# Filler transposes for TensorE, input transfers in waves, and a new order of parts in a fused transformer block

**Profiler page.** One profiled execution on the slowest core, in us unless ns is written; L12 is line 12 of the kernel. 1 busy time (PEld: TensorE's weight loads), 2 busy tenths in 40 slices (PEclk: granted clock), 3 DMA queues, 4 the chain that ended last, 5 costly groups with the idle time before them and its releaser, 6 DMA issues. The chain is left out here.

```text
span 659.9 us, 18504 instructions
## 1 busy us (share of the span) xinstructions
PE 498.4 (76%) x6864; PEld 366.0 (55%) x6864; DVE 494.1 (75%) x1639; ACT 435.5 (66%) x1370; POOL 368.5 (56%) x380
## 2 busy tenths in 40 slices
PE   2886768687769697787888878888878589678863
PEld 1565537465456473565666647566565375456653
DVE  3248799998886959878688978897986966864442
ACT  3347657867757485687878676848667387486761
POOL 0000177777777777777724170777777777337700
PEclk9976878996958679797979798989987789678986
DMA  9011223111111111131304012211111111001100
GB/s 176 17 35 49 69 49 92 28 30 27 29 32 27 27 31 29 28 65 34 93 16 148 7 28 75 94 28 33 27 32 26 29 32 33 16 15 32 29 8 8
DMA packets 32808, 27.83 MB, mean 42 GB/s; under 512 B 16592, under 2 KB 22352, under 8 KB 32720
## 3 DMA queue, kind: packets, MB, share of 16 engines
q0 software_dynamic: 12032, 12.34, 9.4%
q1 hardware_dynamic: 18336, 12.80, 7.3%
q10 hardware_dynamic: 2352, 1.51, 1.1%
HBM read 24.93 MB, written 1.69 MB: 40 GB/s over the span
## 5 line engine op out<-in xcount | busy, mean ns | idle before, releaser
L583 POOL DMA_INDIRECT gath<-key_table,idxT x376 | 368.3, 980 | 257.4 <-issue 146.5
L1230 PE MATMUL ps_i<-kiT,qiT 128*128 128x512 f32 (+5 forms) x192 | 75.0, 511 | 11.7 <-ACT kiT L685 7.6
L780 ACT ACTIVATE pr<-sm,nmx 128x208 f32<-128x208 f32 x128 | 58.9, 462 | 25.5 <-DVE nmx L1088 24.8
L789 ACT ACTIVATE pr<-pr,rden 128x208 f32<-128x208 f32 x128 | 52.6, 459 | 17.9 <-DVE rden L1098 17.5
L1283 PE MATMUL ps_tk<-cst,gath 128*128 128x128 f32 x256 | 50.4, 331 | 11.3 <-ACT kT L761 10.5
L743 ACT COPY qT<-ps_i 64x256 f32<-64x256 f32 x128 | 46.7, 365 | 17.2 <-PE ps_i L1255 16.0
L1230 PEld LDWEIGHTS ps_i<-kiT,qiT 128*128 128x128 f32 x192 | 32.1, 201 | 41.8 <-ACT pos_s L702 17.5
L1316 PE MATMUL ps_ss<-keysT,qT 64*128 64x80 f32 x256 | 33.5, 341 | 21.5 <-DVE oT L1106 20.1
L702 ACT ACTIVATE pos_s<-ps_i 128x512 f32<-128x512 f32 (+5 forms) x96 | 41.6, 453 | 11.6 <-PE ps_i L1230 10.9
L1333 PE MATMUL ps_tp<-cst,pr 128*128 128x128 f32 x128 | 39.1, 326 | 12.9 <-ACT pr L789 12.7
L761 ACT COPY kT<-ps_tk 128x512 f32<-128x512 f32 x64 | 37.3, 583 | 16.8 <-PE ps_ss L1321 11.6
(11 more groups left out here) (155 smaller groups left out, 1245.8 us busy)
## 6 DMA issues: line engine op xcount, KB each, us to landing
early<-picks_scratch SPq DMA_DIRECT2D x8, 1024.0 KB
gath<-key_table,idxT POOLq DMA_INDIRECT x376, 2.5
gath<-key_table SPq DMA_DIRECT2D x8, 128.0 KB, 3.3
out<-xs SPq DMA_DIRECT2D x64, 16.0 KB
cst<-in_shape_constants ACTq DMA_DIRECT2D x1, 596.0 KB, 4.9
xs<-in_L_attn_x SPq DMA_DIRECT2D x4, 128.0 KB, 7.6
key_table<-rows SPq DMA_DIRECT2D x16, 32.0 KB
xs<-in_L_attn_x SPq DMA_DIRECT2D x4, 112.0 KB, 7.2
```

The source lines that it names most:

```text
L583: pool.indirect_dma_start(gath[:, n % RING, slot(g), :], None, table[0:(n + 1) * P, :], bass.IndirectOffsetOnAxis(ap=idxT[:, n % RING, g:g ...
L780: last = nc.scalar.activation(pr[:, k % 2, q, :], sm[:, k % 2, q, :], ACT.Exp, bias=nmx[:, k % 2, q:q + 1], scale=-1.0, accum_out=den[:, k ...
L789: last = nc.scalar.activation(pr[:, k % 2, q, :], pr[:, k % 2, q, :], ACT.Copy, scale=rden[:, k % 2, q:q + 1])
L1230: nc.tensor.matmul(ps_i[1 - e][:, 0:w], qiT[:, h, :], kiT[:, b, a:a + w], start=True, stop=True).then_inc(R["iscore"], 1)
```

**Old kernel.**

| what | before |
| --- | --- |
| time, median of 3 (us) | 660.66 |
| the profiled execution (us), and its span | 661.67, 659.9 |
| granted TensorE clock, mean | 0.847 |
| busy: PE / DVE / ACT / POOL | 76% / 75% / 66% / 56% |
| 128x128 transposes of `pr` on PE, mean of one (ns) | 326 |
| a gather on POOL: busy, then the pause to the next (us) | 0.94, 0.30 |

**Reference program.**

```python
x = x + 0.5 * ffn(layernorm(x))          # silu(gate) * up, hidden 384, int weights / 127
x = x + attn(layernorm(x))
x = x + 0.5 * ffn(layernorm(x))
# attn: an index score per query and key, 4 heads
I = einsum('bths,h->bts', relu(einsum('bthd,bsd->bths', x @ idx_wq, x @ idx_wk)), idx_w)
I = where(local, inf, I); I = where(causal, -inf, I)   # the last 64 keys are always taken
_, idx = top_k(I, 96)
key, value = (c_kv @ W_uk)[bi, idx], (c_kv @ W_uv)[bi, idx]   # gathered per query
key_r = rope((x @ W_kr)[bi, idx])
scores = (einsum(q_c, key_c) + einsum(q_r, key_r)) * scale    # 8 heads
out = softmax(scores) @ value @ W_out
```

**Change tried.** TensorE's order gets 99 new places, called `warm`. At each of them it runs between 1 and 40 transposes of the identity, 721 in all, into a PSUM bank that nobody reads at that time; `own_bank` chooses the bank. They wait for no semaphore, save the first of them for the identity itself. The input transfers are put on the two queues in another order: the identity goes first on ScalarE's queue, the second and third tile of x follow when the last feed-forward weight has landed, then come the attention weights and the constants, and the rest of x is issued only when the constants are in. All of the rest is a new order of parts on TensorE, ScalarE, VectorE and the queues; among others `products` stands before the first tile's `hid1` in TensorE's order instead of behind it, and the picks of most tiles have earlier places in VectorE's order. The parts themselves are as they were.

```diff
@@ TIMETABLE, "PE"
-        "latent": [(3,)],
-        "hid1": [(4, 17, 23, 34, 52, 76, 98, 160, 196, 227, 256, 299, 327, 374, 401, 440)],
-        "products": [(5,)],
...
+        "warm": [(0, 2, 4, 6, 8, 15, 17, 27, 29, 31, 34, 40, 43, 45, 48, 52, 54, 57, 61, 76, 79, 82, 99, 101, 121, 123, 125, 127, 129, 131, 133, 149, 166, 169, 171, 173, 175, 178, 181, 202, 204, 214, 216, 226, 228, 247, 251, 262, 300, 312, 323, 330, 347, 355, 359, 362, 367, 369, 394, 396, 399, 402, 406, 416, 422, 438, 444, 447, 451, 454, 466, 482, 486, 491, 493, 505, 526, 528, 530, 532, 534, 546, 562, 566, 570, 583, 594, 600, 610, 620, 630, 642, 644, 646, 650, 652, 654, 656, 658)],
...
+        "latent": [(7,)],
+        "products": [(9,)],
+        "hid1": [(10, 20, 36, 50, 72, 117, 155, 203, 240, 266, 314, 348, 398, 440, 484, 524)],
...
@@ TIMETABLE, "DVE"
...
-        "pick0": [(30, 52, 74, 103, 135, 168, 201, 240, 287, 331, 363, 404, 444, 486, 524, 569)],
-        "pick1": [(35, 54, 76, 105, 137, 172, 204, 242, 289, 333, 365, 406, 446, 488, 527, 573)],
-        "pick2": [(39, 56, 78, 109, 141, 176, 207, 250, 298, 346, 379, 409, 448, 491, 529, 583)],
-        "pick3": [(41, 58, 80, 115, 143, 178, 209, 252, 301, 348, 381, 411, 450, 493, 531, 585)],
...
+        "pick0": [(28, 51, 74, 92, 119, 163, 192, 238, 284, 328, 358, 394, 440, 481, 521, 559)],
+        "pick1": [(30, 53, 76, 94, 121, 165, 194, 240, 290, 331, 360, 396, 442, 483, 529, 563)],
+        "pick2": [(32, 55, 78, 96, 123, 167, 196, 242, 291, 333, 362, 398, 444, 485, 531, 565)],
+        "pick3": [(34, 57, 80, 98, 125, 169, 198, 244, 293, 335, 364, 400, 446, 487, 533, 567)],
...
+WARM = (10, 5, 1, 1, 3, 12, 3, 18, 10, 7, 2, 3, 7, 2, 4, 12, 9, 3, 8, 3, 6, 10, 4, 3, 4, 2, 16, 13, 17, 5, 4, 9, 6, 9, 6, 5, 25, 5, 5, 40, 8, 2, 5, 2, 5, 38, 9, 7, 2, 2, 2, 9, 3, 10, 10, 7, 2, 4, 6, 4, 23, 5, 4, 4, 5, 14, 9, 4, 6, 6, 9, 6, 3, 8, 2, 3, 9, 10, 6, 4, 5, 8, 10, 9, 11, 4, 3, 1, 6, 2, 4, 2, 5, 6, 5, 2, 14, 1, 29)
...
+def own_bank(place):
+
+    keys, scored, turned, valued, normed, hidden = 0, 0, 0, 0, 0, 0
+    at = sorted((p, part, n, d) for part, rows in TIMETABLE["PE"].items() for d, row in enumerate(rows)
+                for n, p in enumerate(row) if p < place)
+    for _, part, n, d in at:
+        if part in ("key", "hot"):
+            keys += 1
+        elif part == "score":
+            scored = TK["key", n, d] + 1
+        elif part == "turn":
+            turned += 1
+        elif part == "value":
+            valued = n * ND + d + 1
+        elif part == "products":
+            scored = valued = None
+        elif part == "fold":
+            valued = turned
+        normed += part in ("norm1", "norm2")
+        hidden += part in ("hid1", "hid2")
+    own = 0 < normed == hidden
+    assert own or valued == turned or scored == keys
+    return "f1" if own else "tp" if valued == turned else "tk"
...
-        x_in = [sem("x_first_in"), sem("x_rest_in")]
+        x_in = [sem("x_first_in"), sem("x_next_in"), sem("x_rest_in")]
...
             for src, dst in ((w_dkv, wckr[:, 0:DC]), (w_kr, wckr[:, DC:KD]), (iwq, wiq[:, :]),
                              (iwk, wik[:, 0:DH]), (iwk, wik[:, DH:2 * DH])):
                 sp.dma_start(dst, src).then_inc(proj_w_in, 16)
+
+            sp.wait_ge(ffn_w_in[2], 16)
+            for g in range(GROUP):
+                sp.dma_start(stripe(xs[:, 1:3, :], g), of_stripe(x[0, P:3 * P, :], g)).then_inc(x_in[1], 16)
+            for src, dst in ((w_uq, wuq_s[:, :]), (w_uk, wuk_s[:, :]), (w_uv, wuv_s[:, :]), (w_dq, wdq_s[:, :]),
+                             (w_out.rearrange("(c p) d -> p c d", p=P), wout_s[:, :, :]),
+                             (w_qr.rearrange("q (h r) -> q h r", r=DR), wq64[:, :, DC:KD])):
+                sp.dma_start(dst, src).then_inc(lat_w_in, 16)
+            sp.dma_start(cst[:, P:C_END], consts[:, P:C_END]).then_inc(cst_in, 16)
+            sp.dma_start(iw_b[:, :], iw.rearrange("(a d) -> a d", a=1).partition_broadcast(P)).then_inc(cst_in, 16)
+            sp.wait_ge(cst_in, 32)
             for b in range(BATCH):
-                lo = 1 if b == 0 else 0
+                lo = 3 if b == 0 else 0
                 for g in range(GROUP):
                     sp.dma_start(stripe(xs[:, b * TPB + lo:(b + 1) * TPB, :], g),
-                                 of_stripe(x[b, lo * P:, :], g)).then_inc(x_in[1], 16)
+                                 of_stripe(x[b, lo * P:, :], g)).then_inc(x_in[2], 16)
 
             def table_rows(n):
 
@@ -588,16 +626,9 @@
 
         @block.scalar
         def _(act):
+            act.dma_start(ident, consts[:, 0:P]).then_inc(ident_in, 16)
+            act.dma_start(wu_i[:, :, :], w_up.rearrange("(c p) d -> p c d", p=P)).then_inc(ffn_w_in[1], 16)
             act.dma_start(delta[:, 0, :], raw_delta.rearrange("(a d) -> a d", a=1).partition_broadcast(P)).then_inc(delta_in, 16)
-            act.dma_start(wu_i[:, :, :], w_up.rearrange("(c p) d -> p c d", p=P)).then_inc(ffn_w_in[1], 16)
-            act.dma_start(ident, consts[:, 0:P]).then_inc(ident_in, 16)
-            act.dma_start(cst[:, P:C_END], consts[:, P:C_END]).then_inc(cst_in, 16)
-            act.dma_start(iw_b[:, :], iw.rearrange("(a d) -> a d", a=1).partition_broadcast(P)).then_inc(cst_in, 16)
-            for src, dst in ((w_uq, wuq_s[:, :]), (w_uk, wuk_s[:, :]), (w_uv, wuv_s[:, :]), (w_dq, wdq_s[:, :]),
-                             (w_out.rearrange("(c p) d -> p c d", p=P), wout_s[:, :, :]),
-                             (w_qr.rearrange("q (h r) -> q h r", r=DR), wq64[:, :, DC:KD])):
-                act.dma_start(dst, src).then_inc(lat_w_in, 16)
-
 
             nc.scalar.preload_act_table_set("natural_log_exp_and_others")
             act.wait_ge(delta_in, 16)
@@ -870,7 +901,7 @@
                 return part
 
             def stat1(n):
-                dve.wait_ge(x_in[min(n, 1)], 16 * GROUP * (1 if n == 0 else 2))
+                dve.wait_ge(x_in[0 if n == 0 else 1 if n < 3 else 2], 16 * GROUP * (1 if n < 3 else 2))
                 stat("1", n)
 
             def log_sigmoid(k):
@@ -1372,7 +1403,15 @@
                                                 wvo[rows_g, h, :], start=(h == 0), stop=(h == NH - 1))
                 last.then_inc(R["x2_y"], 1)
 
-            run_parts("PE", {"norm1": turned("1"), "gate1": lambda n: gate_up("1", n), "hid1": lambda n: down("1", n),
+            def keep_clock(n):
+
+                if n == 0:
+                    pe.wait_ge(ident_in, 16)
+                unread = {"f1": ps_f1, "tp": ps_tp, "tk": ps_tk}[own_bank(TIMETABLE["PE"]["warm"][0][n])][:, 0:P]
+                for _ in range(WARM[n]):
+                    nc.tensor.transpose(unread, ident, ident)
+
+            run_parts("PE", {"warm": keep_clock, "norm1": turned("1"), "gate1": lambda n: gate_up("1", n), "hid1": lambda n: down("1", n),
```

More of the change, by code:

```diff
@@ L123 @@
     "PE": {
-        "ffn_w": [(0,)],
-        "norm1": [(1, 6, 15, 22, 35, 55, 79, 144, 176, 213, 243, 286, 317, 354, 391, 426)],
-        "gate1": [(2, 9, 19, 26, 37, 67, 84, 151, 185, 216, 247, 291, 321, 357, 397, 430)],
-        "latent": [(3,)],
-        "hid1": [(4, 17, 23, 34, 52, 76, 98, 160, 196, 227, 256, 299, 327, 374, 401, 440)],
-        "products": [(5,)],
-        "normm": [(7, 24, 40, 59, 90, 113, 149, 179, 209, 244, 285, 323, 348, 389, 422, 464)],
-        "fold": [(8,)],
-        "proj": [(10, 27, 42, 61, 92, 122, 153, 187, 224, 255, 288, 325, 362, 395, 431, 466)],
[4 rows of a table removed]
@@ L137 @@
[L137 to L142, removed]
@@ L143 @@
-        "key": [(46, 75, 106, 134, 168, 200, 231, 275, 312, 356, 382, 415, 447, 485, 503, 528),
[3 rows of a table removed]
-        "score": [(49, 89, 120, 154, 186, 220, 254, 287, 324, 359, 403, 433, 463, 494, 518, 537),
[3 rows of a table removed]
-        "turn": [(62, 95, 129, 161, 195, 228, 260, 302, 331, 372, 408, 442, 472, 501, 523, 542),
[3 rows of a table removed]
-        "value": [(68, 104, 135, 165, 202, 235, 267, 304, 340, 376, 413, 448, 478, 504, 525, 544),
[3 rows of a table removed]
-        "mix": [(105, 163, 198, 230, 258, 301, 334, 377, 405, 444, 465, 483, 508, 524, 543, 557)],
[3 rows of a table removed]
+        "warm": [(0, 2, 4, 6, 8, 15, 17, 27, 29, 31, 34, 40, 43, 45, 48, 52, 54, 57, 61, 76, 79, 82, 99, 101, 121, 123, 125, 127, 129, 131, 133, 149, 166, 169, 171, 173, 175, 178, 181, 202, 204, 214, 216, 226, 228, 247, 251, 262, 300, 312, 323, 330, 347, 355, 359, 362, 367, 369, 394, 396, 399, 402, 406, 416, 422, 438, 444, 447, 451, 454, 466, 482, 486, 491, 493, 505, 526, 528, 530, 532, 534, 546, 562, 566, 570, 583, 594, 600, 610, 620, 630, 642, 644, 646, 650, 652, 654, 656, 658)],
@@ new lines @@
+        "ffn_w": [(1,)],
+        "norm1": [(3, 11, 18, 35, 49, 73, 139, 193, 230, 255, 294, 335, 385, 425, 474, 512)],
+        "gate1": [(5, 13, 24, 38, 58, 90, 145, 197, 234, 259, 303, 339, 391, 434, 477, 516)],
+        "latent": [(7,)],
+        "products": [(9,)],
```

(81 more changed lines are left out.)

**Effect.** Run time went down by 6.5%.

The changed kernel takes 617.32 us, the median of 4 executions (612.72 to 618.48), and the kernel before, run beside it, 659.05 us: a ratio of 0.9353, 95% interval 0.9292 to 0.9414. The profiled execution after has a span of 616.6 us, against 659.9, and a mean granted TensorE clock of 0.935, against 0.847.

A forecast was written before the change was run, and what follows sets the result against it. GpSimd's gathers were taken to pace most of the kernel, so only its time without gathers could shrink: start 9 us, last-tile pause about 14, middle 6, tail 1, summed to 30 us, for 631 us; 8 in 10 between 610 and 649.

The forecast's parts named there:

- the fourth, the end of the run: Tail of about 35 us behind the last gather: a chain through engines, TensorE only a part; 1 us off.
- The 475 us that it set for 376 gathers: GpSimd, whole kernel: no gather gets cheaper or is removed, so 376 keep costing some 475 us.
- The pause before the last tile: GpSimd's 18.0 us wait before the last tile: its four picks come earlier in VectorE's order, about 14 us off.
- The middle: Held by VectorE, 86 us busy of 100, and TensorE's clock at 0.90; earlier picks and faster clock may give 6 us.
- The start: 77.8 us until the first indices: transfers needed first no longer share queues, and TensorE gets filler; 9 us off.
- The clock of 0.85: At the start of the kernel before, TensorE's clock was taken to average 0.85, so filler was expected to help.
- In the gather stretch a faster clock buys nothing: Long gather stretches: GpSimd is full, so a faster TensorE clock gains nothing.
- The way to a slower time: Long stretch: 721 transposes, some 240 us, delay keys and scores, gathers wait; near 675 us. Slower by over 1%: 0.06.

**Why the time fell further than the prediction had it.**

The prediction came out in the right direction: it gave 631 us, with 610 to 649 as its range, and the kernel takes 617.32 us. Its mechanism holds: GpSimd's gathers pace the kernel, the change makes none of them cheaper, and all of the gain lies in the times in which GpSimd had nothing to gather. The three stages full of gathers took 255.2, 123.3 and 38.9 us before and 256.8, 124.4 and 39.0 us after. The forecast was 30 us and 41.7 came: three of its four terms were low, and the fourth, the end of the run, had the wrong sign, which by chance took back 5 us of the difference. The 475 us that it set for 376 gathers are 481 by its own 1.28 us each; this changes nothing in the sum.

The main cause of the faster time is the new order: the picks on VectorE that make the next tile's indices no longer stand behind other work that could wait, much of it on earlier tiles' gathers, and more of VectorE's work is done early. The new order of parts alone, with neither transposes nor new transfers, gave 637.69 us against 660.32 us before. VectorE's order by itself wasn't run, but four of its picks put back cost 15 us, and two others, with one part of the gathered keys brought forward for it, 5 us. The larger part of the rest comes from the 721 transposes on top of that order: without them the changed kernel took 633.78 us. What the new transfers give, 3.9 us between two medians whose intervals overlap, isn't settled.

- **The pause before the last tile.** The prediction took 14 us of an 18 us pause off, since the last tile's four picks come earlier in VectorE's order. That was right, and low: the pause fell to the usual 0.30 us. With those four picks alone put back, the last two behind the rotation of the tile before's last gathered keys, the pause returned with 18.45 us and the kernel took 632.46 us.
- **The middle: 6 us were forecast, and 18.4 came.** This is the term that was sized worst. The forecast saw VectorE busy for 86 us of 100 and took the stage to be held by VectorE's work and TensorE's clock. It was VectorE, but by the order of its work more than by the amount. The stage was long through three pauses of GpSimd, before the gathers of tiles 9, 10 and 11; the forecast had named the first and the third, and not the second. GpSimd's gathers behind these pauses, before (start, us, what, and in brackets the idle time before):

```profile
349.62 0.94 POOL L583 DMA_INDIRECT gath<-key_table,idxT  x1 [15.14 <-DVE idxT L992]
375.83 0.94 POOL L583 DMA_INDIRECT gath<-key_table,idxT  x1 [16.04 <-issue]
413.00 1.09 POOL L583 DMA_INDIRECT gath<-key_table,idxT  x1 [17.32 <-DMA key_table<-rows]
```

  After, the first is gone, and the other two are these:

```profile
337.28 0.94 POOL L621 DMA_INDIRECT gath<-key_table,idxT  x1 [5.36 <-issue]
381.47 0.94 POOL L621 DMA_INDIRECT gath<-key_table,idxT  x1 [23.81 <-DMA key_table<-rows]
```

  So 14.8 and 10.7 us went, and 6.5 us came back as a longer wait for table rows. Both that shrank end on VectorE's picks. (The profile names nothing that the second waited for; in both kernels it ends 0.7 us after VectorE has tile 10's indices ready.) Before, the second pick of tile 9 ended at 334.8 us and the third began at 346.0; for tile 10 it was 360.6 and 370.9, and VectorE worked on other parts in nearly all of that time:

```profile
334.43 0.34 DVE L977 MATCH_REPLACE8 isc<-top,isc 128x192 f32<-128x192 f32 x1
...
346.02 0.36 DVE L970 MAX8 top<-isc 128x8 f32<-128x192 f32 x1
...
348.36 0.21 DVE L990 STREAM_TRANSPOSE idxT<-idx 128x32 uint32<-128x32 uint32 x1 [0.21 <-DVE idx L972]
...
360.09 0.48 DVE L977 MATCH_REPLACE8 isc<-top,isc 128x320 f32<-128x320 f32 x1
...
370.86 0.48 DVE L970 MAX8 top<-isc 128x8 f32<-128x320 f32 x1
...
374.67 0.21 DVE L990 STREAM_TRANSPOSE idxT<-idx 128x32 uint32<-128x32 uint32 x1 [0.22 <-DVE idx L972]
```

  After, tile 10's four picks run from 329.6 to 335.9 us with little between them:

```profile
329.62 0.49 DVE L1001 MAX8 top<-isc 128x8 f32<-128x320 f32 x1
...
336.12 0.21 DVE L1021 STREAM_TRANSPOSE idxT<-idx 128x32 uint32<-128x32 uint32 x1 [0.22 <-DVE idx L1003]
```

  With the third and fourth pick of tile 9 put back behind the keys of tile 7 in the changed kernel, the last of which came forward for it, tile 12's gathers started 5.5 us later and the kernel took 622.55 us. Tile 10's picks weren't put back; for them the lines above are the evidence. The order alone shortened the middle by 15.0 us. VectorE's work in the gather stretch ahead rose from 212.5 to 220.3 us, and in the middle it fell from 97.1 to 86.1 us; a part was left for later, since up to tile 12's gathers VectorE had done 346.7 us of work in place of 351.5.
- **The start: 9 us were forecast, and 14.1 came**, in the profiles 5.5 by the order alone, 2.8 more with the new transfers and 5.8 more with the transposes. The forecast counted on the earlier transfers and the transposes, and not on the order. The transfers did bring the feed-forward weights to VectorE at 6.43 instead of 10.46 us, but the constants then came late, and VectorE, whose order has the trigonometric tables ahead of the first tile's activation, stood idle for 8.82 us until 16.81 us. The first activation on VectorE began at 20.27 us, against 19.95 before, so the transfers' part of that term was turned into a new wait. The line of that wait, after:

```profile
16.81 0.44 DVE L879 TENSOR_TENSOR trt<-cst,delta 128x272 f32<-128x272 f32 x1 [8.82 <-DMA iw_b<-in_L_attn_idx_w]
```

  The clock of 0.85 that the forecast read for the start of the kernel before is too high besides: its column reads 1.00 up to 40 us, where the durations show the lower level (next point).
- **The clock.** The up product's six matmuls took 1.49 us at 16.8 us in the kernel before. In the changed kernel, where transposes run ahead of them, they take 0.83 us at 12.0 us, 1.49 us at 28.5 us, and 0.83 us again at 36.9, 49.1 and 63.1 us; without the transposes 1.49 us at 12.8 us, 0.83 us at 41.4 us, and 1.49 us again at 69.5 us, with TensorE's waits of 1 to 2.4 us in between. In the changed kernel the granted clock is 0.50 from 20 to 30 us and 1.00 from 40 to 70 us: the longer time is TensorE's lower level (1.2 GHz), the shorter one its upper (2.4 GHz). The Trainium skill, "TensorE: Matmul & The Clock Gate", section "What's actually happening", says that the clock passes half of its pulses or all of them by how busy the engine has been of late; these rows agree on the two levels. What made the level fall in the changed kernel at about 17 us, where TensorE ran small matmuls with no wait over 0.61 us, they don't tell.
- **In the gather stretch a faster clock buys nothing.** That sentence of the prediction was right: with 296 transposes left out there the stretch's clock fell from 0.93 to 0.84 and the kernel took 617.33 us.
- **Behind the last gather: 1 us off was forecast, and 4.0 us came on.** The prediction took the tail for a chain that the change leaves alone. But the new order leaves more work behind the last gather, 509 of TensorE's matmuls in place of 376, and alone it made the tail 45.7 us in place of 34.7; the transposes then gave 7.0 us back. The trace names what is left: a tile's gate product is six matmuls, and behind the last gather stand those of three tiles' second feed-forward half in place of two. Before, and with the order alone:

```profile
L1196 PE MATMUL ps_f<-xnT,wgT 128*128 128x128 f32 x12 | 2.1, 322 | 0.4 <-ACT xnT L649 0.4
L1223 PE MATMUL ps_f<-xnT,wgT 128*128 128x128 f32 x18 | 3.0, 310 | 0.7 <-ACT xnT L676 0.7
```

  The return of the pause before the last tile doesn't change it: in that run the tail was 38.6 us, with 18 of them too. Which part's new place holds the third tile back wasn't isolated.
- **The way to a slower time** was priced too high, and is real. The prediction charged 0.33 us for a transpose, 240 us for all; that is the time from a matmul's start to its end, and they overlap. The 721 took 102.2 us of TensorE's busy time. In the old order the same transposes made the kernel slower, 670.48 us against 660.32, though the clock rose to 0.912. But they didn't do it in the way that was given: the prediction had gathers waiting in the long stretch, and that stretch kept its length, 255.3 us; the start grew by 3.6 and the middle by 11.4 us. The 675 us of the prediction has no sum behind it.

The timeline of TensorE after has the price in one line (start, us, what):

```profile
38.52 2.13 PE L1412 MATMUL ps_tp<-cst 128*128 128x128 f32 x18
```

Eighteen transposes take 2.13 us, 0.12 us each, and the median duration of one is 273 ns. The Trainium skill, "TensorE: Matmul & The Clock Gate", section "Back-to-back issue gap", says that in a stream it is the gap between matmuls that counts and not one's latency; the line agrees.

**What to carry to other kernels.**

Where one engine issues the gathers that pace a kernel, look at each of its pauses and ask what the next indices stand behind on the engine that makes them: if it is work on data just fetched, or work that could wait, moving a few parts in that engine's order can be worth most of the pause (here 15 us for one of 18). Share of busy time in a stage says little about what the stage must take when the engine could have done part of it in the stage before. Filler for TensorE's clock paid here where chains through TensorE had a part in the time (start, middle, tail); in a stretch that GpSimd's gathers fill it paid nothing, and in the old order it cost 10 us.

**What the runs showed of the hardware that was not expected.**

- Filler at the same count and nearly the same clock (0.912 and 0.935) made one order 10.2 us slower and the other 16.5 us faster.
- The clock's column reads 1.00 in the kernel before from 0 to 40 us, while the same six matmuls take 1.49 us there and 0.83 us later. In that stretch the durations, not the column, tell the level.
- A gather on GpSimd costs 1.25 us from start to start in four rows of five, 0.94 us and a pause of 0.30 us (1.28 to 1.29 us in the mean, without the long pauses), and this did not move with TensorE's clock: 255.2 to 257.0 us for the same 200 gathers in five kernels whose TensorE clock in that stretch lay between 0.81 and 0.93.
